# Gated cross-attention block: a loop over batches rewritten as a straight program of 32 head slots

## What was changed

The loop and the per-batch branches go. One branch at the start chooses between a short program (all batches have their keys in one group of 256) and a long one. The short program is written out as 32 slots, one per head of a chunk, and six more for what is left. In slot t TensorE makes the logits of head t+1, turns the probabilities of head t, makes the query product of head t+3, one output product (row tile) of the chunk before, its share of the second norm's turn and feed-forward part, and the values product of head t. Each kind of product has its own PSUM bank.

x and context come from the host a second time, already turned, and are split without a turn on the chip. The first norm isn't applied to x: its mean is taken out through centred query weights, and its scale is applied in the softmax (as the scale of the minimum and the exponential's input). The context's scale is applied to the keys and values behind their product; keys are made by rows, rotated there, and turned. The second norm is handled the same way: x1 is turned unnormalized, the down weights are centred, and the scale is applied in the last step. The sum of the two halves of the query's rotation and the low part of the query move from VectorE to GpSimd. The router's logits come from one spread row and a row-wise dot product.

The diff, cut to its core:

```diff
-            def tx(n, between=None):
-                for t in range(T):
-                    ...
-                    pe.wait_ge(s["xn_ready"], n * T + t + 1)
-                    turn_norm(t, "tx_full")
+            def x_high(c, k):
+                act.wait_ge(s["xT_i"], 16 * (c + 1))
+                ...
+                act.activation(xT[0][:, k, :], xraw_k[:, k, :], ACT.Copy).then_inc(s["xt_hi"], 1)
...
+            def minima(path, u, tiles=range(T)):
+                ...
+                    dve.wait_ge(s["rs1_ok"], c + 1)
+                    dve.tensor_tensor_reduce(prob(path, u, qt), logit_of(path, qt), bias_of(path), rs1[:, c % 2, qt:qt + 1], 3.4e38,
+                                             ALU.add, ALU.min, lmin[:, u % 2, qt:qt + 1]).then_inc(s["lg_min"], 1)
...
-            lp = load_path(eng, 0)
-            either(eng, lp, lambda path: batch(path, 0, True, False))
-            with eng.Fori(1, B - 1) as b:
-                lp = load_path(eng, b)
-                either(eng, lp, lambda path: batch(path, b, False, False))
-            lp = load_path(eng, B - 1)
-            either(eng, lp, lambda path: batch(path, B - 1, False, True))
...
+            def short():
+                centre_q()
+                q_proj(0)
+                kv_proj(0)
+                q_proj(1)
+                turn_keys(0)
+                logits(SHORT, 0)
+                q_proj(2)
+                for t in range(NU + 6):
+                    c, h = divmod(t, NH)
+                    b = c // NC
+                    if t + 1 < NU:
+                        logits(SHORT, t + 1)
+                    if t < NU:
+                        turn_probs(SHORT, t, 0)
+                        turn_probs(SHORT, t, 1)
+                    ...
+                    i = 4 * (c - 1) + h - 1
+                    if 0 <= i < 4 * NCH:
+                        ...
+                        turn_x1(SHORT, i)
+                    if t + LEAD < NU:
+                        q_proj(t + LEAD)
+                    ...
+                    if h == 0 and c >= 2:
+                        down(2 * (c - 2) + 1)
+                    if h == 2 and 1 <= c <= NCH:
+                        down(2 * (c - 1))
+                    if h == 1 and c >= 2:
+                        pe.wait_ge(s["tx_lo"], min(4 * (c - 1) + 1, 4 * NCH))
+                        up(4 * (c - 2) + 2)
+                    if h == 3 and c >= 1:
+                        pe.wait_ge(s["tx_lo"], 4 * (c - 1) + 3)
+                        up(4 * (c - 1))
+                    if 1 <= c <= NCH:
+                        ...
+                        out_proj(SHORT, 4 * (c - 1) + h)
+                    if h == 1 and c >= 2:
+                        pe.wait_ge(s["fin"], 4 * (c - 2) + 3)
+                        up(4 * (c - 2) + 3)
+                    if h == 3 and c >= 1:
+                        pe.wait_ge(s["fin"], 4 * (c - 1) + 1)
+                        up(4 * (c - 1) + 1)
+                    if t < NU:
+                        weigh_values(SHORT, t, 0)
+                        weigh_values(SHORT, t, 1)
+                    ...
```

More of the change, by code:

```diff
@@ L26 @@
 NG = S // GK
-FILL = 2.3819763e38
+NCH = B * NC
+NU = NCH * NH
+RING = 14
+ERING = 7
+LEAD = 3
+BIG = 1e30
 LN_EPS = 1e-5
@@ L94, in gated_block @@
[L94 to L104, removed]
+        t12 = sb("t12", [P, 3])
+        rms_in = sb("rms_in", [P, KC])
+        s1 = sb("s1", [P, 2, KC])
@@ L120, in gated_block @@
-        flags_b = sb("flags_b", [B, 2], I32)
-        flags = sb("flags", [1, 2 * B], I32)
-        bank = [stack.enter_context(nc.psum_tensor(f"bank{i}", [P, 512], F32)) for i in range(3)]
+        flag_f = sb("flag_f", [1, 3, B, NG])
+        flag_s = sb("flag_s", [1, 3, B])
+        flags = sb("flags", [1, 8], I32)
         lg = stack.enter_context(nc.psum_tensor("lg", [P, 1024], F32))
@@ L161, in gated_block @@
-        s = {n: sem("s_" + n) for n in names.split()}
-        block = stack.enter_context(nc.Block())
[L164 to L179, removed]
@@ L204, in gated_block @@
[L204 to L233, removed]
[L235 to L241 removed]
+        qb = stack.enter_context(nc.psum_tensor("qb", [P, 512], F32))
@@ L330, in _, with rows, load_x @@
-            step(0, 0, first=True)
-            with sp.Fori(0, B - 1) as b:
-                step(b, 1)
-                step(b + 1, 0)
-            step(B - 1, 1, last=True)
-            store(B * NC - 1)
-            sp.wait_ge(s["stored"], 16 * B * NC)
+            def rows(t, i, n):
+                return t.rearrange("b (t p) d -> p (b t) d", p=P)[:, i:i + n, :]
+            def load_x(path, c, half):
+                i = 4 * c + (2 if half == "b" else 0)
+                at = slot_x(path, i)
+                sp.dma_start(xr[:, at:at + 2, :], rows(x, i, 2)).then_inc(x_sem(c, half), 16)
@@ new lines, in long @@
+            def long():
+                prologue()
+                for c in range(NCH):
+                    b = c // NC
+                    if c:
+                        x_low(c, 0)
+                        x_low(c, 1)
+                    if c % 2 == 0:
+                        for g in range(NG):
+                            n = b * NG + g
+                            ctx_scale(n)
+                            ctx_low(LONG, n)
+                            key_rope(n)
+                    ln1_scale(c)
+                    for h in range(NH):
+                        u = c * NH + h
+                        q_sine(u)
+                        q_sum(u)
+                        q_low(LONG, u)
+                        normalize(LONG, u)
+                    if c % 2 == 0:
+                        z_scale(b)
+                        router_rank(b)
+                    for half in range(2):
+                        ln2_scale(2 * c + half)
+                    for t in range(T):
+                        affine(LONG, 4 * c + t)
@@ L760, in _, with prologue @@
-            prologue()
-            pipeline(act, start, attention, outputs)
-            y(B * NC - 1, 1)
-            y(B * NC - 1, 2)
-            ty_hi(B * NC - 1, (0, 1))
-            y(B * NC - 1, 3)
-            ty_hi(B * NC - 1, (2, 3))
-            down_high(B * NC - 1)
+            def prologue():
+                for k in range(KC):
+                    wq_high(k)
+                for k in range(KC):
+                    x_high(0, k)
+                for k in range(KC):
+                    wkv_high(k)
@@ new lines, in long @@
+            def long():
+                prologue()
+                wup_low()
+                wdn_centre()
+                wdn_low()
+                for h in range(NH):
+                    wo_low(h)
+                router_centre()
+                for c in range(NCH):
+                    b = c // NC
+                    if c:
+                        x_low(c, 2)
+                        x_low(c, 3)
+                    if c % 2 == 0:
+                        for g in range(NG):
+                            n = b * NG + g
+                            ctx_stats(LONG, n, 0)
+                            ctx_stats(LONG, n, 1)
+                            value_low(LONG, n, b, g)
+                            key_low(LONG, n, g)
+                            mask_bias(LONG, n, g)
+                    for t in range(T):
+                        ln1(LONG, c, t)
+                    for h in range(NH):
+                        u = c * NH + h
+                        q_cos(u)
+                        minima(LONG, u)
+                        inverses(u)
+                        for kt in range(LONG.nk):
+                            probs_low(LONG, u, kt)
+                        enc_low(LONG, u)
+                    for t in range(T):
+                        residual(LONG, 4 * c + t)
+                    if c % 2 == 0:
+                        router_row(b)
+                        router_max(b)
+                        router_gate(b)
+                    for half in range(2):
+                        x1_low(4 * c + 2 * half)
+                        x1_low(4 * c + 2 * half + 1)
+                        down_low(2 * c + half)
+                        for t in range(2):
+                            final(LONG, 4 * c + 2 * half + t)
@@ L1200, in product, with centre_q @@
                 return last
-            def turn(dst, src, n=P):
-                return pe.transpose(dst, src, ident[0:n, 0:n])
-            def turn_norm(t, full):
+            def centre_q():
+                pe.wait_ge(s["s1_ok"], 1)
                 for k in range(KC):
-                    last = turn(tbank[t % 2][:, k * P:(k + 1) * P], norm[:, t, k * P:(k + 1) * P])
-                last.then_inc(s[full], 1)
-            def tx(n, between=None):
-                for t in range(T):
-                    if t == 2 and between:
-                        between()
-                    if t >= 2:
-                        pe.wait_ge(s["tx_done"], n * T + t - 1)
-                    pe.wait_ge(s["xn_ready"], n * T + t + 1)
```

(127 more changed lines are left out.)

1925 lines of the change are left out of this document (888 added, 1037 removed).

## The computation

```python
# x (4, 1024, 512), ctx (4, 1024, 512), 4 query heads of 128, one key/value head, 8 low-rank experts of rank 16, top 2
def xattn(x, ctx, mask):                      # mask: only the padded tail of each batch is attended
    xn, mn = rmsnorm(x, scale), rmsnorm(ctx, scale)
    q = rope(xn @ q_w, pos=S..2S) * 128 ** -0.5
    k, v = rope(mn @ k_w, pos=0..S), mn @ v_w
    probs = softmax(where(mask, q @ k.T, -2.38e38))
    return (probs @ v) @ out_w
def ffn(x):
    gates = softmax(top2(x[:, 0] @ router_w.T))
    return x + sum_e gates[e] * (x @ down[e].T) @ up[e].T
x = x + tanh(g_xattn) * xattn(layernorm(x), ctx, mask)
x = x + tanh(g_ffn) * ffn(layernorm(x))
```

## The kernel as it stood

| | before |
|---|---|
| time, median of 3 runs (lowest, highest) | 518.5 us (517.95, 518.65) |
| span of the profiled execution | 521.2 us |
| TensorE busy | 433.8 us (83%) |
| VectorE busy | 351.2 us (67%) |
| ScalarE busy | 255.5 us (49%) |
| GpSimd busy | 241.2 us (46%) |
| mean DMA rate | 48 GB/s |

### Its profile

How to read it: one execution, slowest core, us unless ns; L and a number is a source line. 1 busy time by engine, 2 the same in 40 slices (tenths; PEclk the granted TensorE clock), 3 DMA queues, 4 the chain that set the end, 5 groups by cost and what they waited for, 6 DMA issues and landing times.

```text
span 521.2 us, 8525 instructions
## 1 busy us (share of the span) xinstructions
PE 433.8 (83%) x2285; PEld 355.5 (68%) x2286; DVE 351.2 (67%) x859; ACT 255.5 (49%) x597; POOL 241.2 (46%) x495
## 2 busy tenths in 40 slices
PE   0659489989799999989389999989789999987854
PEld 0448377877578778867268778877568778866642
DVE  4737576779657976788436886779656877767432
ACT  1426456457434854485304765466433764474130
POOL 3432353476342762577124663476352763454240
PEclk9969699999989999999769999999999999999977
DMA  7640000020301102100401102010401102001002
GB/s 220 218 110 2 1 1 1 9 73 2 118 33 42 42 1 82 47 36 2 150 7 42 42 1 82 20 63 1 138 14 42 41 1 81 2 1 69 15 4 80
DMA packets 18067, 25.18 MB, mean 48 GB/s; under 512 B 5425, under 2 KB 7481, under 8 KB 17857
## 3 DMA queue, kind: packets, MB, share of 16 engines
q1 hardware_dynamic: 17920, 24.27, 13.9%
q0 software_dynamic: 64, 0.00, 0.0%
HBM read 15.88 MB, written 8.39 MB: 47 GB/s over the span
## 4 chain that ended last, share of the span: by engine, by line
PE 50%; issue 11%; DVE 11%; ACT 10%; POOL 6%; DVEq 0%; ACTq 0%; POOLq 0%
PE tp L1198 15%; PE bank L1198 14%; PE lg L1198 11%; PE enc L1330 4%; ACT probs L581 4%; PE bank L1203 3%; DVE xT_l L779 3%; PE tp L1203 3%; ACT pT_h L552 2%; ACT xT_h L552 2%; POOL probs L390 2%; PE enc L1198 2%; POOL norm L380 1%; DVE probs L838 1%; ACT norm L593 1%
## 5 line engine op out<-in xcount | busy, mean ns | idle before, releaser
L390 POOL TENSOR_SCALAR probs<-probs,lrec 128x256 f32<-128x256 f32 x128 | 59.2, 481 | 78.1 <-DVE lrec L844 72.1
L581 ACT ACTIVATE probs<-probs,lmin 128x256 f32<-128x256 f32 x128 | 63.7, 500 | 48.9 <-DVE lmin L838 48.9
L779 DVE TENSOR_TENSOR xT_l<-bank,xT_h 128x512 fp32r<-128x512 f32 x64 | 42.4, 686 | 21.0 <-ACT xT_h L552 17.7
L1203 PE MATMUL bank<-ident,norm 128*128 128x128 f32 x256 | 39.6, 291 | 19.6 <-POOL norm L380 9.6
L838 DVE CUSTOM_DVE_ANT_0 probs<-lg,bias 128x256 f32<-128x256 f32 x128 | 47.1, 421 | 10.2 <-PE lg L1198 9.2
L1198 PE MATMUL tp<-wo_h,eT_h 128*128 128x512 f32 x128 | 52.2, 408 | 1.5 <-DVE eT_l L779 1.5
L552 ACT ACTIVATE xT_h<-bank 128x512 fp32r<-128x512 f32 x64 | 36.8, 595 | 29.5 <-PE bank L1203 29.5
L1198 PE MATMUL tp<-wo_l,eT_h 128*128 128x512 f32 x128 | 51.1, 399 | 0.0
L1198 PE MATMUL tp<-wo_h,eT_l 128*128 128x512 f32 x128 | 51.0, 399 | 0.0
L442 POOL TENSOR_TENSOR q_sin<-q_swap,qtab 128x512 f32<-128x512 f32 x25 | 32.3, 1291 | 39.1 <-ACT q_swap L568 39.1
L1203 PEld LDWEIGHTS bank<-ident,norm 128*128 128x128 f32 x256 | 30.0, 148 | 28.8 <-DVE xT_l L779 12.0
(11 more groups left out here) (182 smaller groups left out, 1185.5 us busy)
## 6 DMA issues: line engine op xcount, KB each, us to landing
x<-in_x_dram SPq DMA_DIRECT2D x16, 512.0 KB, 3.7
out_dram<-x SPq DMA_DIRECT2D x8, 1024.0 KB, 4.4
probs<-in_ctx_dram SPq DMA_DIRECT2D x4, 512.0 KB
qtab<-in_q_table_dram SPq DMA_DIRECT2D x1, 1024.0 KB, 7.9
ktab<-in_k_table_dram SPq DMA_DIRECT2D x4, 256.0 KB
norm<-in_L_xattn_out_w_dram SPq DMA_DIRECT2D x1, 1024.0 KB, 5.4
x<-in_L_xattn_kv_w_dram SPq DMA_DIRECT2D x1, 512.0 KB, 9.7
x<-in_L_ffn_lora_down_dram SPq DMA_DIRECT2D x1, 256.0 KB, 6.8
```

The source lines that it names most:

```text
L390: pool.tensor_scalar(p, p, lrec[:, h * T + qt:h * T + qt + 1], 1.0, ALU.mult, ALU.mult)\
L581: act.activation(p, p, ACT.Exp, bias=lmin[:, i:i + 1], scale=-1.0, accum_out=lsum[:, i:i + 1]).then_inc(s["ex_done"], 1)
L779: dve.tensor_tensor(dst, src, high.bitcast(F32), ALU.subtract).then_inc(s[done], inc)
L1203: return pe.transpose(dst, src, ident[0:n, 0:n])
```

## Expected

The prediction took TensorE to bound the steady stretches and still set the pace after. Start about 50 us, four slots 38, 28 full slots 336 and end about 31 summed to 455 us, range 430 to 482.

## Timing with the edit

Change in run time: +6.9%.

The kernel after takes 554.9 us (median of four runs, 552.29 to 556.07), the one before 518.58 us beside it: ratio 1.069, 95% interval 1.0635 to 1.0747. It is slower by some 36 us, where 455 us had been forecast. (The profile of the kernel before is of an execution some 4 us longer than its median, so the two profiled spans, 521.2 and 552.7 us, lie 31.5 us apart.)

The account below looks back on a forecast made before the run.

Parts of the forecast that it names:

- A slot of about 12 us: Each of 28 full slots: 11.1 us of TensorE's work, slower than the other engines' work, so about 12 us; 336 us together.
- Four slots at 9.5 us at the beginning: Four slots after the first turned probabilities, without output and feed-forward work: 9.5 us each, 38 us together.
- TensorE bounds the steady stretch: Between 160 and 220 us of the kernel before, TensorE is busy 57.8 of 60 us; it still sets the pace afterwards.
- 160 transposes: TensorE's 128 transposes of x and 32 of context are removed, about 18 us.
- the loop's stalls: Three stalls between the batches' parts, 10.4, 5.2 and 5.7 us; removing the loop's turns saves about 21 us, 3 at low clock.
- The start at 50 us: From the kernel's beginning to the first turned probabilities: about 50 us, 53 before.
- The end at 31 us: Output products of the last chunk and dependent feed-forward steps at the kernel's end: about 31 us, 36 before.
- The strongest other side: In-order engines and single-owner banks make residual, turn, down, up handshakes add up: slot 15 us, about 540 us; slower 0.06.

## Review

### Why the prediction was wrong

The main cause of the outcome: work was taken away, but the engines' fixed orders and, in the end, one shared PSUM bank turned the gain into waiting. TensorE stands before the second `up` product of each pair until VectorE has done the last step of the first tile, which stands late in VectorE's and GpSimd's queues; with that step and GpSimd's affine step moved forward and nothing else changed, the kernel took 524.9 us instead of 554.9. Against the kernel before, the middle, from the first to the last turned probabilities, gained 2.2 us only (424.7 us, 426.9 before), and the start is 14.4 and the end 19.3 us longer; with the queues of the middle and the start reordered, the end's banks set apart and one split left to VectorE as well, the kernel took 504.0 us against 518.6.

The forecast of 455 us was a sum: 50 us to the first turned probabilities, four slots at 9.5, 28 slots at 12, and 31 for the end behind the last values product. Measured by the same cuts these are 67.8, 50.1, 385.8 and 49.0 us. Of the 98 us missed, the 28 slots have 50.

- *A slot of about 12 us: wrong, and the step that failed.* It was 11.1 us of TensorE's work and 0.9 us for waits, for each of 28 slots, on the ground that the other engines have less work per slot. The 28 slots took 13.8 us each. The busy sums were about right (in eight slots of 115.6 us TensorE has 93 us of work at the median intervals, 11.6 per slot with the context's share; VectorE is busy for 79.7 us, GpSimd for 74.7); what they can't show is in which place of its queue an engine has the one step that TensorE waits for. In 22 of the slots that place decided: they took 12.3 us each, and with the two steps named above moved forward 10.9, about as long as TensorE's work in them. For the other six, two at each change of batch, the sum had no term of its own. They took 114.5 us, 19.1 each: work of 14.9 and 11.4 us at the median intervals in such a pair, where a plain slot has 11.0, then waits of TensorE of 5.3 to 6.6 us and of 2.1 us, and the low clock behind them. With the two steps moved they took 114.4 us, with the context's steps put later instead 109.6. So about 31 of the 50 us are shown to be the order in the queues. What is left of the miss lies in those six slots, 42 us above the 12 us each of the sum (the other 22 then give 23 back): some 13 us of it are the extra work, the rest waits and the low clock, of which no run undid more than 5 us.
- *Four slots at 9.5 us at the beginning: wrong, 50.1 us in all and not 38.* They had been 53.5 us before. No run was made for them.
- *TensorE bounds the steady stretch, and 160 transposes and the loop's stalls go: right in what goes, not in the bound.* Matmul work in the middle, at the median interval of each form, fell from 354.5 to 326.8 us (8 us of that moved to the end). The stalls of 5 to 10 us with no visible releaser at the batches' boundaries are gone. But TensorE's work fills 93 of 115.6 us of the new steady stretch; only with the two steps moved does it set the pace, in 22 of the 28 slots.
- *The low clock behind the new waits had no term in the sum: wrong.* In the middle the mean granted clock was 0.93 (0.96 before), with 12 stretches at 1.2 GHz that add up to 61.4 us, where the kernel before had 4 with 31 us; each fell behind TensorE's idle time, and of the 16 waits of 2 us or more 12 had such a stretch behind them. Intervals between matmuls lengthened this way cost 29.2 us, against 15.5 before. The Trainium skill, "TensorE: Matmul & The Clock Gate", Terms, gives the penalty as the throttled time times the missing share of the clock; that is 30.7 us for 61.4 us at half speed, and the trace comes near with 29.2. (It comes out so if an interval of up to three times its median counts as slow; with a tighter line between slow intervals and gaps it is 22 to 25 us.)
- *The start at 50 us: wrong, 67.8.* The keys' product began at 34.9 us (34.6 before), but from there the first batch's keys went through scaling, a rotation on GpSimd in four steps, a turn and two parts, each in a queue behind the queries' steps; the first logits came at 54.2 us (41.4 before). With two steps exchanged in ScalarE's and GpSimd's order and the other edits, the first probabilities were turned at 61.0 us. What makes up the other 7.6 us against the kernel before was not tried alone.
- *The end at 31 us: wrong, 49.0.* The 31 us were counted from behind the last values product (36 before); cut at the last turned probabilities the end is 60.2 us, 40.9 before. It was modelled on the old end, where the last chunk's feed-forward part ran once over 512 columns in three banks. Now it runs in two pairs of tiles through one bank, where the product behind each turn waits 1.4 us for the eviction and the one behind each `up` 0.84 us for the last step. With the output products alone in other banks, one behind the other, the end was no shorter (64.0 us by that second cut); with the turns, `down` and `up` in idle banks too it was 50.0 us.
- *The strongest other side, a slot of 15 us and about 540 us because handshakes add up: close to what came* (13.8 us and 554.9). I gave slower 6 chances in 100. It named residual, turn, down and up and the banks; the runs show that in the middle the order inside the queues was the part that could be undone, 30 us without one more bank.
- *That GpSimd has too much was not what held the slots*, though its busy time rose by 64 us and ScalarE waits 112 us for its sums. With the rotation's sum and low part back on VectorE the kernel took 572.6 us: VectorE's queue, in which the last step that TensorE waits for stands, got longer.

### What to carry to other kernels

Engines with less work than the slot is long are no proof that a slot is met: for each wait of the bounding engine, find the step that releases it and count what stands ahead of it in its own engine's queue, waits for third engines and for transfers among it. Don't price all slots by the plain one: here six slots that also bring in a new batch's context took 19.1 us each, where the other 22 took 12.3. Put the step that frees the bounding engine's bank first, and give the last pieces of work, where nothing overlaps, the banks that stand idle by then. Add the low clock to the price of a wait of TensorE: 12 of the 16 waits of 2 us or more in the middle were followed by 3.4 or 6.8 us at 1.2 GHz.

### What the runs showed of the hardware

A subtraction of two SBUF tiles of 128x512 on VectorE takes 0.68 us with nothing beside it. Beside an instruction of GpSimd that reads two SBUF tiles of that size it took over 1.7 us, in 13 of 16 cases in the kernel after and in seven of 32 with the whole split on VectorE; such a case has about 1.2 us beside that one instruction and 0.6 us behind it. GpSimd's pieces took 1667 ns in the mean, against about 1300 ns for its other steps with two such tiles. It goes the other way too: GpSimd's affine step, which reads one SBUF tile, takes 0.77 us, but where it stood beside the subtractions of VectorE it took 2.24 to 2.25 us, and two of these ran in it at their 0.68 us. The row with VectorE doing the whole split (ns minimum/median/maximum):

```profile
L468 POOL TENSOR_SCALAR xr<-xr,sm x32: 756/767/2252, 173.2 to 536.0; 128x512 f32<-128x512 f32 x32
```

The Trainium skill, "SBUF — State Buffer", "SBUF: two separate sides", says that a VectorE instruction with two SBUF inputs and a GpSimd instruction that reads SBUF take the shared port pair as an exclusive lock for a whole instruction; these durations agree with it: one engine stands while the other's instruction runs at its usual speed. Sharing such work out over the two engines bought nothing: four pieces on VectorE alone cost it 28.4 us in the whole kernel, two shared with GpSimd 24.8 us, and the kernel was 6 us faster with all on VectorE.
